# Two blurred and mixed convolutions on eight cores: channel 2's loads and a band's load change their place in the queue

## The diff under test

The last four of channel 2's eight pieces and the edge pixels of channels 2 and 3 are issued in the head, ahead of all side copies, where they were issued between steps 0 and 3 (with the edge pixels at step 2). The load of channel 1's band is issued after the second side copy (`m == 1 - LEAD`) and no longer at step `UP`, which is 2. It still waits until the band of channel 0 has been read.

```diff
             load_w0(w0_rest, GROUP_CH, NCH, w0_rest_loaded)
-            for n in range(PIECES - LEAD):
+            for n in range(PIECES):
                 load_piece(2, n)
+            load_edge(1)
...
                     stack_side(m + LEAD)
-                    if 0 <= m < LEAD:
-                        load_piece(2, PIECES - LEAD + m)
...
-                    if m == UP:
+                    if m == 1 - LEAD:
                         load_band(1)
-                        load_edge(1)
```

## The program it belongs to

```python
def reference(x, L0_conv_w, L1_conv_weight, L1_conv_bias):     # x: (8, 8, 1024, 1024)
    # _gn: group norm with 4 groups, so over pairs of channels
    # layer 0: 13x13 depthwise convolution, reflect padding
    x = x + _L0_conv_ref(_gn(x), L0_conv_w)
    # layer 1: 3x3 convolution over all 8 channels with binarized weights, edge padding
    x = x + _L1_conv_ref(_gn(x), L1_conv_weight, L1_conv_bias)
    return x
```

## The kernel as it stood

| | before |
|---|---|
| measured time, median of 3 | 594.52 us (594.49 to 635.67) |
| the profiled execution's own time | 593.52 us |
| its span, slowest core | 591.7 us |
| spans of the 8 cores | 587.1 to 591.7 us |
| TensorE busy | 528.1 us (89%) |
| VectorE busy | 504.1 us (85%) |
| ScalarE busy | 411.3 us (70%) |
| first matmul of the convolution | 44.41 us |
| window 60 to 80 us: TensorE, VectorE busy | 17.07, 19.01 us |
| window 80 to 100 us: TensorE, VectorE busy | 20.00, 19.97 us |

### Its profile

One profiled execution on the slowest core, in us unless ns is written; L12 is line 12 of the kernel. 1 busy time (PEld: TensorE's weight loads), 2 busy tenths in 40 slices (PEclk: granted clock), 3 DMA queues, 4 the chain that ended last, 5 costly groups with the idle time before them and its releaser, 6 DMA issues.

```text
span 591.7 us, 8075 instructions; the slowest of 8 cores (587.1 to 591.7 us)
## 1 busy us (share of the span) xinstructions
PE 528.1 (89%) x2914; PEld 238.4 (40%) x2914; DVE 504.1 (85%) x584; ACT 411.3 (70%) x453; POOL 130.9 (22%) x69
## 2 busy tenths in 40 slices
PE   0009899999999999999999999879999999999997
PEld 0003334443443434443434444335555555554453
DVE  3779999889999889999789985289898888886894
ACT  1036758686878768787686867489888887677770
POOL 1405244442443434344342440000000000000000
PEclk9999989999999999999999999969999999999999
DMA  8985899989979999979779999998999999999967
GB/s 229 319 266 172 244 306 262 285 224 274 257 212 286 268 236 275 246 197 243 181 201 248 242 252 250 217 265 235 319 344 339 346 337 341 335 331 336 318 222 241
DMA packets 112446, 158.32 MB, mean 268 GB/s; under 512 B 6687, under 2 KB 85407, under 8 KB 112407
## 3 DMA queue, kind: packets, MB, share of 16 engines
q1 hardware_dynamic: 39474, 91.75, 54.4%
q10 hardware_dynamic: 72933, 66.06, 36.5%
HBM read 74.82 MB, written 67.11 MB: 240 GB/s over the span
## 4 chain that ended last, share of the span: by engine, by line
PE 53%; DMA 27%; DVE 10%; SPq 5%; ACT 3%; issue 2%; DVEq 0%; ACTq 0%
PE acc L479 38%; DMA x<-y 11%; PE acc L495 10%; DMA mixed<-y 6%; DMA x<-in_xb 3%; PE acc L560 3%; DVE halves L856 3%; DMA halves_y<-y 3%; SPq L296 2%; DVE xbn L775 2%; DMA mixed<-mixed 2%; DMA sides<-halves 2%; SPq L352 2%; DVE x L928 1%; SPq L338 1%
## 5 line engine op out<-in xcount | busy, mean ns | idle before, releaser
L479 PE MATMUL acc<-halves,both_weights 128*128 128x512 f16 x1152 | 263.5, 385 | 7.9 <-DVE both_weights L849 5.6
L560 PE MATMUL acc<-x,sign 128*128 128x512 f16 x584 | 177.4, 386 | 5.4 <-ACT x L695 3.0
L479 PEld LDWEIGHTS acc<-halves,both_weights 128*128 128x128 f16 x1152 | 109.3, 99 | 157.1 <-issue 28.7
L856 DVE SCALAR_TENSOR_TENSOR halves<-x,gain,halves 128x1040 f16<-128x1040 f32 x64 | 95.6, 1495 | 15.8 <-ACT halves L607 15.7
L441 POOL TENSOR_TENSOR mixed<-x 128x1040 f32<-128x1040 f32 x32 | 64.6, 2017 | 153.8 <-DVE halves L856 144.1
L928 DVE TENSOR_TENSOR x<-halves,x 128x2048 f16<-128x2048 f32 (+2 forms) x39 | 83.9, 2152 | 12.0 <-ACT x L688 11.8
L775 DVE BATCH_NORM_STATS2 xbn<-x 128x6 f32<-128x508 f32 (+1 forms) x128 | 79.1, 670 | 15.0 <-DMA x<-in_xb 15.0
L869 DVE SCALAR_TENSOR_TENSOR yst<-acc,unscale,halves_y 128x1024 f32<-128x1024 f32 x64 | 81.8, 1278 | 11.0 <-issue 5.4
L615 ACT ACTIVATE halves_y<-acc,level,unscale 128x1024 f32<-128x1024 f32 x32 | 38.5, 1204 | 69.1 <-PE acc L497 35.9
L624 ACT ACTIVATE square_buf<-yst,unlevel 128x1024 f16<-128x1024 f32 x64 | 72.7, 1136 | 15.6 <-DVE yst L869 15.6
L441 POOL TENSOR_TENSOR x<-x 128x1040 f32<-128x1040 f32 x32 | 65.9, 2061 | 65.9 <-DVE halves L856 57.2
(11 more groups left out here) (97 smaller groups left out, 409.1 us busy)
## 6 DMA issues: line engine op xcount, KB each, us to landing
y<-yst ACTq DMA_DIRECT2D x31, 1024.0 KB, 7.0
x<-in_xb SPq DMA_DIRECT2D x56, 520.0 KB, 6.1
y<-yst ACTq DMA_DIRECT2D x21, 896.0 KB, 10.3
x<-y SPq DMA_DIRECT2D x31, 448.0 KB
sides<-halves SPq DMA_DIRECT2D x96, 130.0 KB, 4.4
y<-spare_out ACTq DMA_DIRECT2D x7, 896.0 KB, 10.4
x<-y SPq DMA_DIRECT2D x22, 256.0 KB, 5.0
y<-both_weights ACTq DMA_DIRECT2D x6, 896.0 KB, 10.8
```

Source lines behind the costliest of these rows:

```text
L479: mm = nc.tensor.matmul(sums(part)[:, a:a + 4, :], wt[k % 2][:, w:w + P], part_rows(src[r])[:, a:a + 4, j:j + J_OUT], start=starts and j = ...
L560: mm = nc.tensor.matmul(out, wt, src[:, c0 + tap - 1:c1 + tap - 1, 1:1 + J_OUT], start=first, stop=last)
L856: nc.vector.scalar_tensor_tensor(out=part_rows(lo[m % RING]), in0=part_source(n, part), scalar=gain[g % 2][:], in1=part_rows(hi[m % RING]) ...
```

## Expected

In the first 75 us, where the change acts, loads were taken to set the start. 594.5 - 4.4 (old wait gone) + 3.0 (new wait and low clock) = 593.1 us; predicted 593.0 us, range 589.5 to 597.0.

## Timing with the edit

New time over old: 1.011, so slower.

| | before | changed |
|---|---|---|
| measured time, median | 594.86 us | 601.70 us |
| ratio, 95% interval | | 1.011 (1.0088 to 1.0131) |
| spans of the 8 cores | 587.1 to 591.7 us | 591.1 to 599.8 us |
| TensorE busy, slowest core | 528.1 us | 529.8 us |
| TensorE waiting for a side copy, slowest core | 2.9 us | 8.8 us |

The change makes the kernel 1.1% slower; the medians are 6.8 us apart. The medians are of five executions, one of which fell in a slower state of the chip, and the ratio leaves that one out. The slowest core is now core 6 (it was core 0); core 6 went from 588.6 to 599.8 us, and the mean of the eight spans from 589.0 to 595.3 us. No core is spared: before, TensorE waited 0.8 to 2.9 us for side copies on each core up to 110 us, now 6.2 to 10.2 us.

A forecast was written before the change was run, and what follows sets the result against it.

The forecast's parts named there:

- The start of the convolution stays: First 75 us: TensorE still begins the 13x13 convolution at 44.4 us, since channels 0 and 1 load ahead of everything moved.
- The old wait goes, worth 4.4 us: TensorE's side-copy wait at 70.8 to 73.7 us disappears: 2.94 us plus some 1.5 us of slow matmuls, 4.4 us in all.
- The early band holds up nothing: SyncE's queue: the early band goes in after two side copies, takes 1.2 us and delays nothing.
- The first side copy lands near 51 us, a new wait of 1.5 us: Head: 2.4 MB more ahead delays the copy from near 46 us; TensorE, needing it at 49.65 us, waits about 1.5 us.
- their 7.3 us: Head of SyncE's queue: the added 2.4 MB take 7.3 us at 330 GB/s, after the queue formerly ran dry near 43.5 us.
- 1.5 us for the low clock: At the new first wait TensorE's clock has not yet risen; 1.5 us more is allowed for that.
- VectorE may keep part of the gain: VectorE, nearly full from 60 to 100 us, may keep part of even the small gain; no separate size given.
- The strongest way to the other side: Head drains at 280 GB/s, first copy past 52 us, low clock through second step, VectorE swallows the gain: 597 us.

## Review

### Why the prediction was wrong

The kernel was forecast at 593.0 us, 589.5 to 597.0, a little faster; it took 601.7 us and was 1.1% slower. The main cause is the first side copy: it stands in SyncE's queue behind all of channel 2 and the edge pixels, its 16 shares come through that queue at different paces, and on the slowest core the last lands only at 57.0 us, so that TensorE stands for 8.8 us near the start of the convolution (6.2 to 10.2 us over the cores). With the first four side copies issued from ScalarE's queue instead, all loads as in the change, that wait was 1.7 us and the kernel took 595.4 us, against 594.7 us for the kernel before in the same series of runs.

- "The start of the convolution stays": right. The first matmul of the convolution came at 43.4 us on core 6 before and at 43.2 us after.
- "The old wait goes, worth 4.4 us": right in kind, and in size for the cores that had that wait. No side copy holds TensorE between 60 and 80 us any more. Between the 101st and the 173rd matmul of the trace core 6 made up 4.4 us (10.9 us late, then 6.6) and core 0 4.7 us; core 1, which had not waited there, made up 0.1 us, and core 2, which had waited 0.7 us, 1.0 us.
- "The early band holds up nothing": right. Put back into its old place it left the wait at 8.9 us (600.3 us in all), and alone it cost nothing (592.7 us, ratio 0.9983, interval 0.9965 to 1.0001).
- "The first side copy lands near 51 us, a new wait of 1.5 us": this is the step that failed. The wait was 8.8 us on the slowest core and 10.0 us on core 0, whose trace the forecast was made from. Two things were wrong in it. First, TensorE waits for all 16 shares of the copy, and a mean rate gives at best the time of the middle one. On core 6 the middle share landed at 51.7 us and the last at 57.0 us; over the cores the last came 2.9 to 5.3 us after the middle. The warning was in the trace of before: on core 0 the first side copy's middle share landed at 45.6 us and its last at 48.2, with only 1.4 us left before TensorE asked for it at 49.65. With 1.06 MB more in the head instead of 2.4 MB, the wait was 2.7 us on core 6, though the middle share had landed before TensorE asked. Second, even the middle share was late by 3.3 to 5.7 us and not by 1.5. The 2.4 MB were near their 7.3 us (from the middle share of channel 2's fourth piece to that of the edge pixels it was 7.6 us on core 0 and 8.3 us on core 6), but they were counted from 43.5 us, where the mean rate fell, and not from the 45.6 us at which the copy's middle share had landed; and TensorE asked at 48.3 us on cores 0 and 6, not at 49.65. That 51.7 us on core 6 is near the forecast's 51 is therefore in part luck: on core 0 it was 54.0 us.
- "1.5 us for the low clock": near. From the end of the wait to the 101st matmul core 6 lost 2.2 us more, the other cores 1.2 to 2.6 us; 24 matmuls took 6.28 us behind the wait and the next 24 took 5.39 us, with a granted clock of 0.57 from 50 to 60 us.
- "VectorE may keep part of the gain": right and small. From the 173rd to the 351st matmul core 6 lost 0.7 us, and TensorE waited 0.7 us there for the means that VectorE forms for the next pair of channels, where it had not waited before. Four cores lost 0.7 us so; the other four made up 2.0 to 4.1 us.

The sum with the measured terms of core 6, up to the 351st matmul: + 8.8 (wait) + 2.2 (low clock and what hangs on it) - 4.4 (old wait gone) + 0.7 = 7.3 us. The median of the eight cores was 5.6 us late there, and 6.8 us lie between the medians of the runs. Core 6 lost another 4.7 us in the second layer and the median core next to nothing; whether the change has a part in that stays open. The strongest way to the other side was named as a slower drain at 280 GB/s and put at 597 us. It had the right place, but also took the copy to land all at once.

"Because a DMA runs on up to 16 SDMA engines that finish independently, and the semaphore counts them", says the Trainium skill (DMA: Bandwidth & Descriptors, Why a DMA increments its semaphore by 16 and not by 1). The trace agrees: the 16 increments of the first side copy, one copy of 130 KB, came between 48.1 and 57.0 us. By that sentence the wait is set by the slowest engine, and a mean rate can't give it.

Open is why the shares drift so far apart (on core 6 the last was 3.0 us behind the next to last, on core 3 not at all), and why from 50 to 58 us core 6 moved only some 230 GB/s with the DMA engines busy, where it had moved 320 before. Both the loads and the side copies had slower packets in that stretch. The slow packets began within about 2 us of the first share of the first side copy, which landed at 48.1 us on core 6 and at 51.6 us on core 0, so loads and side copies under way together are a possible reason; but the drift is older than that: on core 6 the last share of channel 2's third piece was already 4.6 us behind the middle one, at 45.8 us. No run here took these apart.

### What to carry to other kernels

Here a small copy that an engine waited for came when its last share had got past everything issued before it on the same queue. So take the lag of the last share from the trace of before, beside the mean rate, and take it from the loads: behind an emptied queue the copy itself shows less of it (1.1 us here, where the last load ahead of it had 2.5 us). Keep the queue short ahead of the first such copies, or issue them from a queue that has no loads on it; in this kernel that brought back the time of before, and no gain over it. A queue that runs dry is no proof that there is room for a load in front: here the room lay behind the first small copies, not ahead of them.

### What the runs showed that was not expected

- Behind the full head of loads the 16 shares of one 130 KB copy landed over 8.9 us (48.1 to 57.0, core 6); for the same copy with half of channel 2 in the head it was 1.9 us (44.2 to 46.1), and with six of its eight pieces 5.5 us (46.5 to 52.0). The loads ahead of it were spread too, and in the kernel before as well: channel 2's fourth piece landed over 5.8 us there (40.0 to 45.8).
- Packets of 4160 bytes of the loads took 161 ns at the median up to 48 us on core 6 and 261 to 278 ns at the median from 50 to 56 us, when loads, side copies and the band were pending together; the 1040-byte packets of the side copies took 73 to 84 ns at the median there and 46 ns at their quickest. With the band put back into its old place the 4160-byte packets were as slow (260 to 309 ns at the median), so the band is not what slows them.
- A copy issued on ScalarE's queue overtook the loads pending on SyncE's and landed 7.8 us earlier (49.2 instead of 57.0).
